# Relative queries of a causal attention laid out by DMA instead of by repeated weights, with the banks of the first batch moved

**Profiler page.** One profiled execution on the slowest core, in us unless ns is written; L12 is line 12 of the kernel. 1 busy time (PEld: TensorE's weight loads), 2 busy tenths in 40 slices (PEclk: granted clock), 3 DMA queues, 4 the chain that ended last, 5 costly groups with the idle time before them and its releaser, 6 DMA issues.

```text
span 944.7 us, 21455 instructions
## 1 busy us (share of the span) xinstructions
PE 764.6 (81%) x8384; PEld 548.1 (58%) x8384; DVE 449.9 (48%) x1528; ACT 495.8 (52%) x1013; POOL 178.9 (19%) x306
## 2 busy tenths in 40 slices
PE   1677888798987899988999987678786787489994
PEld 0466777576765576675565753255553563267773
DVE  3154543665545364435345552474765535521416
ACT  0335555457754659765658753548554554233321
POOL 4200101000010000010000003033324382115411
PEclk9999999899997999998999998989998998879998
DMA  3500110001300001200000410110411120011011
GB/s 99 178 2 2 68 61 2 1 3 45 114 2 12 1 13 48 89 25 12 2 13 2 130 31 20 44 29 26 154 46 45 42 61 23 6 29 46 23 34 37
DMA packets 36440, 38.29 MB, mean 41 GB/s; under 512 B 8982, under 2 KB 26220, under 8 KB 36212
## 3 DMA queue, kind: packets, MB, share of 16 engines
q1 hardware_dynamic: 34548, 33.65, 11.8%
q0 software_dynamic: 1536, 3.15, 1.1%
q10 hardware_dynamic: 256, 0.13, 0.0%
HBM read 19.87 MB, written 16.91 MB: 39 GB/s over the span
## 4 chain that ended last, share of the span: by engine, by line
PE 54%; DVE 17%; issue 14%; ACT 10%; ACTq 1%; another core or an unknown queue 1%; DMA 1%; POOL 1%; SPq 1%; POOLq 0%; DVEq 0%
PE ps L1696 5%; PE ps L1545 5%; PE ps L1566 4%; PE ps L1711 4%; PE ps L1771 4%; PE ps L1473 3%; PE ps L1579 3%; PE ps L1548 3%; PE ps L1783 3%; ACT late L908 3%; ACT probsT L758 3%; PE ps L1542 2%; PE ps L1646 2%; PE ps L1794 2%; DVE stats L1017 2%
## 5 line engine op out<-in xcount | busy, mean ns | idle before, releaser
L908 ACT ACTIVATE late<-ps,j_bias 128x512 f32<-128x512 f32 x256 | 174.7, 694 | 152.6 <-PE ps L1696 131.3
L1171 DVE TENSOR_REDUCE neg_max<-ps 128x2 f32<-128x32 f32 (+31 forms) x128 | 90.5, 707 | 166.7 <-PE ps L1551 161.5
L1696 PE MATMUL ps<-q_heads,k_parts 128*128 128x512 f32 x256 | 135.1, 542 | 20.4 <-ACT late L908 17.6
L758 ACT ACTIVATE probsT<-ps 128x128 f32<-128x128 f32 (+3 forms) x256 | 98.1, 438 | 81.0 <-PE ps L1566 67.3
L834 ACT ACTIVATE probs<-ps,neg_max 128x16 f32<-128x16 f32 (+31 forms) x256 | 110.5, 495 | 32.2 <-DVE neg_max L1171 32.2
L627 POOL TENSOR_TENSOR q_wide<-qT,eighth_mask 128x1024 f32<-128x1024 f32 x16 | 31.2, 1950 | 368.4 <-PE ps L1551 285.7
L1566 PE MATMUL ps<-ident,probs 128*128 128x128 f32 x640 | 95.6, 280 | 2.1 <-ACT probs L834 2.1
L1696 PEld LDWEIGHTS ps<-q_heads,k_parts 128*128 128x128 f32 x256 | 49.8, 200 | 72.3 <-ACT late L908 47.5
L1545 PE MATMUL ps<-kT_two,q_wide 64*64 64x262 f32 (+16 forms) x1024 | 72.7, 347 | 15.8 <-ACT probsT L758 10.3
L1566 PEld LDWEIGHTS ps<-ident,probs 128*128 128x128 f32 x640 | 74.9, 142 | 18.2 <-issue 8.2
L1711 PE MATMUL ps<-late,v_two 128*9 128x512 f32 x512 | 73.0, 636 | 9.5 <-DVE late L1157 8.3
(11 more groups left out here) (265 smaller groups left out, 1245.7 us busy)
## 6 DMA issues: line engine op xcount, KB each, us to landing
k_parts<-k_half SPq DMA_DIRECT2D x16, 256.0 KB, 3.3
q_parts<-q_half SPq DMA_DIRECT2D x16, 256.0 KB, 3.5
k_parts<-k_parts SPq DMA_DIRECT2D x16, 256.0 KB, 3.1
q_heads<-q_parts SPq DMA_DIRECT2D x64, 64.0 KB, 2.1
x_by_expert<-q_heads SPq DMA_DIRECT2D x3, 960.0 KB, 7.6
probsT<-x_by_expert SPq DMA_DIRECT2D x45, 64.0 KB
y_by_expert<-probsT SPq DMA_DIRECT2D x45, 64.0 KB
late<-in_L_ffn_w_dram SPq DMA_DIRECT2D x1, 2048.0 KB
```

The lines of the kernel that those rows point to most:

```text
L758: return nc.scalar.activation(o, i, ACT.Copy)
L908: nc.scalar.activation(head_probs[:, i % SLOTS, :], ps[:, banks[i % len(banks)], :], ACT.Exp, bias=j_bias[:]).then_inc(e2_ready.sem, 1)
L1171: nc.vector.tensor_reduce(neg_max[:, n % 4, :], ps[:, k:k + OCT, 0:QS * (n + 1)], axis=AXX, op=ALU.max, negate=True).then_inc(max_ready.se ...
L1696: mm(ps[:, banks[i % R], :], k_parts[:, hg, kc * P:(kc + 1) * P], q_heads[:, hg % 2, g, :], start=True, stop=True).then_inc(s2_ready.sem, 1)
```

**Timings so far.**

| what | before |
|---|---|
| median of 3 runs | 938.23 us (934.29 to 940.42) |
| the profiled execution's own time | 946.77 us |
| its span | 944.7 us |
| TensorE busy / weight loads | 764.6 us (81%) / 548.1 us |
| VectorE / ScalarE / GpSimd busy | 449.9 / 495.8 / 178.9 us |
| DMA packets | 36440, 38.29 MB |
| mean granted TensorE clock | 0.949 |

**Reference program.**

```python
x = x + _layernorm(_L0_attn_ref(_layernorm(x), Wq, bq, Wk, bk, Wv, bv, Wo, bo, rel_key))
x = x + _layernorm(_L0_ffn_ref(_layernorm(x), w_gate, w_up, w_down))
x = x + _layernorm(_L1_attn_ref(_layernorm(x), qW, qb, kW, kb, vW, vb, oW, ob, J))
x = x + _layernorm(_L1_ffn_ref(_layernorm(x), gate_w, w1, b1, w2, b2))

def _L0_attn_ref(x, Wq, bq, Wk, bk, Wv, bv, Wo, bo, rel_key):   # 16 heads of 8 channels
    q, k, v = [split_heads(x @ W + b) for W, b in ((Wq, bq), (Wk, bk), (Wv, bv))]
    scores = jnp.einsum('bhid,bhjd->bhij', q, k)
    rel = jnp.einsum('bhid,pd->bhip', q, rel_key)               # 256 distances
    rel_idx = jnp.clip(j - i + p - 1, 0, p - 1)
    bias = jnp.take_along_axis(rel, rel_idx, axis=3)
    logits = jnp.where(j <= i, (scores + bias) * hd ** -0.5, -inf)
    return merge_heads(softmax(logits) @ v) @ Wo + bo
```

**Patch.** The repeated weights and their products are gone. Each batch has one more projection, the queries by token with the channels in the order (octet, d, head); VectorE adds the bias and scales, a DMA writes the result to DRAM, and eight DMAs for each tile read it back into the diagonal layout of `q_rel`, which GpSimd has zeroed once. The rows of `toep`, `q_wide`, `ahead_pick` and `probsT` take the order that goes with it, so that ScalarE's copy of the turned probabilities reads with a stride. The queue of SP issues the loads of the experts' and the quaternion weights after the first two tiles' relative queries. In the first batch the turned probabilities go to banks 5 and 6, and the 20 weight pieces to bank 7 alone. Some pieces change slots, and the sums of the experts are cut into more pieces.

```diff
-    FILLS = {"H": (2, 4, 6, 8), "R": tuple(range(0, 4 * T, 2)),
+    FILLS = {"H": (2, 4, 6, 8, 10),
...
             if a < B:
-                put(r, 0, "R", a, 4)
+                put(r, 0, "R", a, 1)
+                put(r, 14, "R", a, 1)
+                put(r, 30, "R", a, 1)
...
-                put(r, 13 + late, "R", a, 4)
                 put(r, 17 + late, "F", f, 17)
-                put(r, 34 + late, "R", a, 4)
...
             if a + 1 < B:
-                put(r, 50, "H", a + 1, 10)
-                put(r, 60, "R", a + 1, 4)
+                put(r, 45, "H", a + 1, 12)
+                put(r, 52, "R", a + 1, 1)
...
-        yield from [("H", 0)] * 10 + [("R", 0)] * 4
+        yield from [("H", 0)] * 6 + [("R", 0)] + [("H", 0)] * 6
...
             # queue of SP
+            def head(b):
...
+                sp.wait_ge(b7_free, fill_no["H", b, 4] + 1)
+                sp.dma_start(q_nat_dram[b].rearrange("t n i e c -> (n i) t (e c)"), q_nat[:]).then_inc(q_nat_out.sem, 16)
+                yield
+            def relative(b):
+                if b == 0:
+                    sp.wait_ge(q_rel_zero, 1)
+                sp.wait_ge(q_nat_out.sem, q_nat_out.at(b + 1, 0))
+                for t in range(T):
+                    if b * T + t >= 2:
+                        sp.wait_ge(scores_ready.sem, scores_ready.at(b, SPT * (t - 1)))
+                    for i in range(QB):
+                        sp.dma_start(q_rel[i:P:QB, t % 2, :, i, :],
+                                     q_nat_dram[b][t, :, i, :, :].rearrange("n e c -> e n c")).then_inc(q_rel_in[t % 2], 16)
+                    yield
+            def weights(b):
+                sp.dma_start(w1_in, w1.rearrange("(m p) e d -> p m e d", p=P)).then_inc(ld_experts, 16)
+                sp.dma_start(w2_in[:], w2).then_inc(ld_experts, 16)
...
         # GpSimd
+            pool.memset(q_rel[:], 0.0).then_inc(q_rel_zero, 1)
...
         def turned_bank(b, n, o):
-            return (QV, QS_BANK)[o] if b == 1 else 2 * (n % 2) + o
+            return (QV, QS_BANK)[o] if b < 2 else 2 * (n % 2) + o
...
         # ScalarE, at the start
-            for r in range(0, P, RR):
-                for i in range(QB):
-                    c = S - QB - NREL + 1 + i
-                    rows = slice(r + i * D, r + (i + 1) * D)
-                    act.dma_start(toep[rows, c:c + NREL], rel_rows[rows, :]).then_inc(toep_dma, 16)
-            act.wait_ge(j_ready, 1)
...
+            for i in range(QB):
...
+                c = S - QB - NREL + 1 + i
+                act.dma_start(toep[i:P:QB, c:c + NREL], rel_rows[i:P:QB, :]).then_inc(toep_dma, 16)
...
         # VectorE
-            def relative(b):
...
-                        for j in range(4):
-                            c = 4 * half + j
-                            last = nc.vector.scalar_tensor_tensor(
-                                out=q_rel[:, t % 2, :, c, :],
...
+                full("H", b, 4)
+                if b:
+                    dve.wait_ge(q_nat_out.sem, q_nat_out.at(b, 0))
+                nc.vector.scalar_tensor_tensor(
+                    out=q_nat[:], in0=token_tiles(B7), scalar=SCALE, op0=ALU.mult, op1=ALU.add,
+                    in1=q_bias_nat[:].rearrange("p o d c -> p (o d c)").unsqueeze(1).broadcast_to([P, T, P])
+                    ).then_inc(b7_free, 1)
...
         # TensorE
+                fill("H", b, 4)
+                by_distance = w_qkvo[:, 0, :].rearrange("e (o c d) -> e o d c", o=OCT, d=D)
+                for t in range(T):
+                    last = mm(bank7[:, t * P:(t + 1) * P], head_T[:, t * P:(t + 1) * P], by_distance,
+                              start=True, stop=True)
+                last.then_inc(b7_full, 1)
...
-            def relative(b):
...
-                for t in range(T):
-                    for half in range(2):
-                        fill("R", b, 4 * t + 2 * half)
-                        for j in range(4):
-                            last = mm(bank7[:, j * P:(j + 1) * P], wq_rep[:, 4 * half + j, :, :, :],
-                                      head_T[:, t * P:(t + 1) * P], start=True, stop=True)
-                        last.then_inc(b7_full, 1)
...
             def weights(b):
                 pe.wait_ge(wf_ready, 1)
+                pe.wait_ge(b7_free, fill_no["H", b, 10] + 1)
                 for k, (kind, a) in enumerate(PREP):
...
+                    if (kind, a) == ("w1", 0):
+                        pe.wait_ge(ld_experts, 2 * 16)
-                    if k >= 2:
-                        pe.wait_ge((prep_act, prep_dve)[k % 2], k // 2)
-                    bank = ps[:, QV + k % 2, :]
+                    if k:
+                        pe.wait_ge((prep_dve, prep_act)[k % 2], (k + 1) // 2)
+                    bank = bank7
...
             def scores(b, n):
...
-                    pe.wait_ge(b7_free, fill_no["R", b, 4 * t + 2] + 1)
-                if b * NST + n >= 2 and (b != 1 or n < 2):
+                    pe.wait_ge(q_rel_in[t % 2], 16 * QB * (b * T // 2 + t // 2 + 1))
+                if b >= 2:
                     pe.wait_ge(pT_first.sem, pT_first.at(b, n - 1))
                     pe.wait_ge(pT_second.sem, pT_second.at(b, n - 1))
```

More of the change, by code:

```diff
@@ L111, in plan @@
             if q - 1 == 0:
-                put(r, 52, "N", 0, 18)
+                put(r, 52, "N", 0, 20)
             if q - 1 == 1:
                 put(r, 51, "N", 1, 5)
-                put(r, 59, "N", 1, 13)
+                put(r, 59, "N", 1, 15)
                 put(r, 30, "X", 0, NX, 2)
@@ L118, in plan @@
                 put(r, 10, "N", 2, 5)
-                put(r, 18, "N", 2, 13)
-                put(r, 10, "X", 1, NX - 4, 3)
+                put(r, 18, "N", 2, 15)
+                put(r, 13, "X", 1, NX - 4, 3)
                 put(r, 33, "C", 0, 4, 3)
-                put(r, 50, "C", 0, 2)
-        yield from [("H", 0)] * 10 + [("R", 0)] * 4
+                put(r, 50, "C", 0, 4)
+        yield from [("H", 0)] * 6 + [("R", 0)] + [("H", 0)] * 6
         for r in range(B + 2):
@@ L142, in plan @@
             yield from [("X", LAST - 1)] * 3
-            yield from [("C", LAST - 2)] * (2, 2, 1, 1, 0, 0, 0, 0)[k]
-            yield from [("C", LAST - 1)] * (0, 0, 0, 0, 0, 4, 1, 1)[k]
+            yield from [("C", LAST - 2)] * (2, 2, 2, 2, 0, 0, 0, 0)[k]
+            yield from [("C", LAST - 1)] * (0, 0, 0, 0, 0, 4, 2, 2)[k]
         yield ("D", LAST)
@@ L198, in build_sandwich @@
         v_bias = sb("v_bias", [P, 1])
-        wq_rep = sb("wq_rep", [P, HO, OCT, QB, D])
+        q_nat = sb("q_nat", [P, T, P])
         far_bias = sb("far_bias", [P, 1])
-        q_bias_rep = sb("q_bias_rep", [P, HO])
+        q_bias_rep = sb("q_bias_rep", [P, P])
+        q_bias_nat = sb("q_bias_nat", [P, OCT, D, HO])
         bias_pick = sb("bias_pick", [P, P], f32r)
@@ L308, in build_sandwich @@
                           for n in "kq"]
+        q_nat_dram = [nc.dram_tensor(f"q_by_token_{b}", [T, BPT, QB, OCT * D, HO], f32, kind="Internal").ap()
+                      for b in range(B)]
         x_dram = [nc.dram_tensor(f"x_by_expert_{b}", [ROWS, P], f32, kind="Internal").ap() for b in range(LAST)]
@@ L342, in build_sandwich @@
         ld_bias = sem("ld_bias")
+        ld_experts = sem("ld_experts")
+        q_rel_zero = sem("q_rel_zero")
+        q_rel_in = [sem(f"q_rel_in{k}") for k in range(2)]
         toep_dma = sem("toep_dma")
@@ L454, in _ @@
                 sp.dma_start(qbias_in[:, m, :, :], w.rearrange("(a w) o -> a w o", a=1)).then_inc(ld_rows, 16)
-            for hh in range(2):
-                for i in range(QB):
-                    sp.dma_start(q_bias_rep[hh * RR + i * D:hh * RR + (i + 1) * D, :],
-                                 bq.rearrange("(z c d) -> z d c", z=2, d=D)[hh],
-                                 allow_slow_non_contiguous=True).then_inc(ld_bias, 16)
+            sp.dma_start(q_bias_rep[:], bq.rearrange("(a e) -> a e", a=1).broadcast_to([P, P])).then_inc(ld_bias, 16)
             for b in range(1, B):
@@ L469, in _ @@
             sp.dma_start(b2_sb[:], b2).then_inc(ld_moe, 16)
[L470 to L480, removed]
             def spread_k(b, hg):
@@ L495, in spread_q @@
                                  q_dram[b][hg * GH + g].rearrange("c d s -> (c d) s")).then_inc(q_spread[hg].sem, 16)
[L497 to L501, removed]
+            def head(b):
+                for _ in range(5):
+                    yield
+                sp.wait_ge(b7_free, fill_no["H", b, 4] + 1)
+                sp.dma_start(q_nat_dram[b].rearrange("t n i e c -> (n i) t (e c)"), q_nat[:]).then_inc(q_nat_out.sem, 16)
+                yield
@@ new lines, in weights @@
+            def weights(b):
+                sp.dma_start(w1_in, w1.rearrange("(m p) e d -> p m e d", p=P)).then_inc(ld_experts, 16)
+                sp.dma_start(w2_in[:], w2).then_inc(ld_experts, 16)
+                for m, w in enumerate(MATS):
+                    for c in range(4):
```

(89 more changed lines are left out.)

67 lines of the change are left out of this document (31 added, 36 removed).

**Estimate beforehand.** TensorE was taken to set the pace in the causal attention; 28 us back from its net removed work, 2 us or so gained in the first batch and 3 us lost at the start gave 911 us, range 895 to 926.

**Outcome.** Faster: a run takes 4.4% less time than it did.

The changed kernel takes 899.45 us in the median of four runs, against 938.12 us (934.29 to 940.42, now four runs too): 38.7 us less. Three of its runs lie at 898.22 to 899.78 us; the fourth, slow at a granted clock of 0.739, took 985.57 us and stays out of the ratio. The ratio is 0.9559, with a 95% interval of 0.9521 to 0.9597; the quotient of the medians, 0.9588, lies inside it.

A forecast was written before the change was run, and what follows sets the result against it.

The forecast's parts named there:

- the banks: First batch: scores that no longer wait for the copies of turned probabilities gain 2 us or so.
- the start: Start of the kernel: issues and groups removed, against a store and read-back and later expert weights; put at 3 us lost.
- the products: Causal attention: 32 groups of four repeated-weight products go, at 1.71 to 2.06 us each, about 55 us of TensorE.
- the later reads at no cost: Gathers after the start have a whole tile's time and no engine waits for them, so no cost was counted.
- two thirds: Share of some 42 us net TensorE time after the first ten slots expected back at the end: 28 us.
- 6.4 were forecast there: Start: two groups of products with their VectorE parts go, 6.4 us.
- 47 us were forecast: Net TensorE time removed: about 55 us of products less about 8 us for four added projections.
- 3 us lost: Net forecast for the start, gains and losses together.
- 10 us lost: Start: first scores wait for the queries' store and read-back in small pieces, estimated at 10 us.
- near 62 us: Start: 4.2 MB of expert weights take 25 us at 166 GB/s, land then, and stall TensorE's fifth weight piece.
- The eight issues that went: Start: eight issues of the shifted rows at 0.63 us go, 5 us.
- The feared slowing of ScalarE's strided copies: Adverse case: copies grow by a third and small reads delay transfers and scores; the gain is eaten, ending at 945 us.

**Why the prediction was right in direction and too small.**

The forecast was 911 us, 27 us faster; the kernel takes 899.45 us, 38.7 us faster. The direction and the range held, and the size came near only because errors cancelled: three parts were put too low (the banks, the start, the pieces moved on VectorE) and two too high (the products, the later reads at no cost).

**Main cause, under-sized: the banks of the first batch.** The forecast gave "2 us or so" to scores that no longer wait for copies. With the turned probabilities of the first batch alone put back into the banks of the scores, the changed kernel took 920.1 us, 20.7 us more. That is over half of the gain. Over 16 steps of the first batch TensorE was busy 45.9 of 56.1 us before, 45.1 of 56.1 us with the banks put back, and 41.8 of 41.8 us in the changed kernel. The forecast took its view of what sets the pace from a stretch late in the causal attention (155.9 of 170 us busy) and used it for the first batch, where TensorE stood still for 18% of the time. The term that failed is the 2 us; TensorE's waits for ScalarE's copies of the turned probabilities, 10.2 us in these 16 steps of the kernel before, point to it.

**The products: the price was read in the wrong place.** The 32 groups of four products with the repeated weights were put at 55 us, from 1.71 us for one group in the first 60 us, where one of its matmuls takes 421 ns (median). Behind 60 us a matmul takes 275 ns, and the page of the kernel before has all 256 at 41.6 us busy:

```profile
L1473 PE MATMUL ps<-head_T,wq_rep 128*128 128x128 f32 x256 | 41.6, 314 | 5.3 <-DVE q_rel L1097 2.8
```

The granted clock reads 1.00 from 30 to 60 us as from 60 to 120 us, so these rows do not say why the early ones are longer. Of the net behind the start two thirds were expected back, 28 us. With the products left out of the kernel before and nothing else changed, it took 917.3 us against 940.1: 22.8 us, of them 7 in the start (6.4 were forecast there, counted apart). The rest of the first batch gave nothing, as waits for copies set its steps. Batches 1 to 3 gave 17.4 us, for 22 groups that were busy 27.1 us there: the share of two thirds was about right, the size was not. In these batches TensorE's busy time fell by 18.4 us (364.3 to 345.9) and its idle time stayed (42.6 and 43.6 us), so TensorE did set the pace there, as forecast. Over the whole kernel the change took 24.1 us off TensorE's busy time, where 47 us were forecast. The added projections cost about 2 us in them: the changed kernel without the reads, which has them, took 391.6 us for the three batches, and before without the products 389.5 us.

**The start: the wrong sign.** It was put at 3 us lost; it is a gain, 11.6 us when VectorE takes the maximum of the first step and 7.8 us at that of step 8. Store and read-back of the queries were counted as 10 us lost. They do take that (22.2 to 32 us), but they run beside the other projections: without the reads the first maximum comes at 32.2 us instead of 32.7. What failed besides is the landing of the expert weights: "near 62 us", from the mean of 166 GB/s over the first 30 us. They landed at 50.7 us, 4.2 MB in 14.6 us from the first issue, or 287 GB/s as worked out from these numbers, and TensorE began the piece that needs them there, against 59.0 us in the kernel before. The row with the 166 GB/s has the DMA engines busy 0.53 of the time; while the weights moved (36.7 to 50.7 us) they were busy 0.88 of it at 313 GB/s. A mean rate over a stretch in which the DMA engines are half idle is no rate of a large transfer. The stall was 7.3 us. The eight issues that went are worth about what was said, 5 us: with sixteen again, and the sine behind them, the kernel took 904.2 us.

**The reads: not free later.** The small reads of later tiles were to cost nothing, as no engine waits for them. That missed: without the reads the changed kernel took 884.3 us, 15.2 us less. 11.5 us of it are there by step 8 of the first batch, from the stall of the start: SP's queue has the expert weights behind the issues of 16 reads. That another order alone would save them is argued and not shown, as no run changed it. 5.8 us more are in batches 2 and 3, and 2 to 3 us are made up again before the end. The feared slowing of ScalarE's strided copies did not come: 438 ns in the mean before and after, and 597 and 596 ns for the widest, 128x512.

**Not in the forecast at all: the sums cut in pieces.** With VectorE's expert sums whole again the kernel took 907.2 us, 7.7 us more, because the divisions of the quaternion attention waited behind a sum, and TensorE 4.9 us for them at one point. The scatter and the tiles moved with them are worth nothing measurable (900.4 us).

By these runs: banks 20.7, products 22.8, sums 7.7, start 4.8, together 56.0 us, less 15.2 for the reads, is 40.8 us; 38.7 were measured. The sum isn't exact: the added projections have no run of their own, the parts overlap, and the median of the kernel before itself lay between 938.1 and 940.1 us when the runs were made.

**What to carry to other kernels.**

Ask of each stage by itself what its busiest engine waits for, and take the price of an instruction from the stage in which it lies: the products cost 1.71 us a group in the start and 1.23 us in the batches behind. Removed work paid here only where TensorE was not waiting for another engine, and a wait for a shared PSUM bank can be worth more than the work. Where banks come free in one stage, give the output of the transposes a bank of its own before taking work away. When many small DMAs are put on a queue, count their issue time for whatever is behind them in that queue, and cut long pieces of an engine on which others wait.

**What the runs showed of the hardware.**

The price of a read in 32-byte pieces lay in its issue. The reads into `q_rel`, from 20 to 60 us in the kernel after:

```profile
L504 SPq DMA_DIRECT2D q_rel<-q_by_token x20: 542/609/1589, 24.6 to 59.4; - x20
...
DMA to landing us min/median/max: 2.2/2.4/3.4
```

Each read lands 2.4 us after its issue, although it has some 270 packets (the kernel without the 128 reads moves 34.8 thousand fewer). But the queue needs 0.61 us to issue it, and once 1.59 us, so 16 of them hold up what is behind them for 11.4 us (24.6 to 36.0 us). The Trainium skill, page "DMA: Bandwidth & Descriptors", section "Issuing engines are not separate DMA queues", calls the time to initiate a DMA usually small relative to the DMA itself. In this start it was not: one issue is a quarter of its 2.4 us to landing, the 16 issues took 11.4 us while each read landed within 3.4 us of its own, and the stall of 7.3 us goes when the reads go. The 36 thousand packets that the change adds raised the share of the 16 DMA engines of queue q1 only from 11.8% to 14.6%.
